# Another order and other engines for the first group in the prologue of an attention and expert kernel

**Trace summary.** One profiled execution on the slowest core, in us unless ns is written; L12 is line 12 of the kernel. 1 busy time (PEld: TensorE's weight loads), 2 busy tenths in 40 slices (PEclk: granted clock), 3 DMA queues, 4 the chain that ended last, 5 costly groups with the idle time before them and its releaser, 6 DMA issues.

```text
span 1453.2 us, 43956 instructions
## 1 busy us (share of the span) xinstructions
PE 1317.9 (91%) x15550; PEld 1081.8 (74%) x15551; DVE 1034.0 (71%) x2252; ACT 919.0 (63%) x1686; POOL 730.5 (50%) x744
## 2 busy tenths in 40 slices
PE   4789999999999998467999999999999999999996
PEld 2566766777767677321788888888888888888885
DVE  5678888888888889698556566566666565656663
ACT  3577777777777776467455565655555555556563
POOL 5455555555555554201356555555555555655553
PEclk9899999999999999755899999999999999999998
DMA  5336555555555545591345444444454444444442
GB/s 180 86 91 164 147 152 152 154 157 147 151 147 150 143 118 147 176 337 56 64 76 83 73 82 75 83 75 83 73 81 78 78 79 75 83 75 81 74 83 37
DMA packets 311458, 161.59 MB, mean 111 GB/s; under 512 B 229504, under 2 KB 290080, under 8 KB 310240
## 3 DMA queue, kind: packets, MB, share of 16 engines
q1 hardware_dynamic: 284000, 120.47, 32.5%
q0 software_dynamic: 27264, 38.41, 16.2%
HBM read 72.28 MB, written 53.23 MB: 86 GB/s over the span
## 4 chain that ended last, share of the span: by engine, by line
PE 51%; DMA 0%; issue 0%; POOL 0%; SPq 0%; ACT 0%; DVE 0%; POOLq 0%
PE pe_h L1365 26%; PE pe_y L1379 26%; DMA rows_in<-xn_rows,idx_st 0%; DMA xe_T<-xe_hl 0%; POOL out_rows L1293 0%; SPq L1263 0%; DVE xe_hl L1421 0%; ACT xe_hl L1316 0%; ACT y_sb L1327 0%; POOL rows_in L1283 0%; DVE idx_st L1409 0%; POOLq L1292 0%; SPq L1259 0%
## 5 line engine op out<-in xcount | busy, mean ns | idle before, releaser
L1365 PE MATMUL pe_h<-xe_T,we_sb 128*128 128x256 f16 x3408 | 420.4, 274 | 13.6 <-DMA xe_T<-xe_hl 13.4
L1379 PE MATMUL pe_y<-we_sb,h_hl 128*128 x3408 | 418.1, 273 | 0.0
L1427 DVE TENSOR_TENSOR sq_sb<-r_sb 128x512 f32<-128x512 f32 x284 | 195.9, 690 | 278.8 <-ACT r_sb L1337 278.8
L1365 PEld LDWEIGHTS pe_h<-xe_T,we_sb 128*128 x3408 | 334.1, 98 | 54.6 <-issue 15.0
L1379 PEld LDWEIGHTS pe_y<-we_sb,h_hl 128*128 128x128 f16 x3408 | 333.5, 98 | 38.6
L1283 POOL DMA_INDIRECT rows_in<-xn_rows,idx_st x142 | 161.1, 1134 | 366.4 <-DVE idx_st L1409 335.3
L1337 ACT ACTIVATE r_sb<-pe_h 128x512 f32<-128x512 f32 x284 | 167.6, 590 | 186.7 <-PE pe_h L1365 186.7
L1293 POOL DMA_INDIRECT out_rows<-y_sb,idx_st x142 | 251.4, 1771 | 57.6 <-issue 42.4
L1430 DVE TENSOR_TENSOR h_hl<-sq_sb,h_hl 128x512 f16<-128x512 f32 x284 | 196.5, 692 | 11.6 <-DVE sq_sb L1427 0.6
L1341 ACT ACTIVATE h_hl<-r_sb 128x512 f16<-128x512 f32 x284 | 179.1, 630 | 9.0
L1327 ACT ACTIVATE y_sb<-pe_y,p_st 128x256 f32<-128x256 f32 x142 | 67.1, 474 | 120.4 <-PE pe_y L1379 111.8
(11 more groups left out here) (160 smaller groups left out, 1873.1 us busy)
## 6 DMA issues: line engine op xcount, KB each, us to landing
wp_raw<-in_w SPq DMA_DIRECT2D x64, 256.0 KB, 4.6
w_split<-wp_s SPq DMA_DIRECT2D x64, 256.0 KB, 4.1
we_sb<-w_split SPq DMA_DIRECT2D x8, 2048.0 KB, 14.9
xg<-in_x SPq DMA_DIRECT2D x16, 512.0 KB, 5.0
cg<-in_ctxT SPq DMA_DIRECT2D x16, 512.0 KB, 5.3
qd<-q_hl SPq DMA_DIRECT2D x128, 64.0 KB, 3.6
out_rows<-x SPq DMA_DIRECT2D x64, 128.0 KB, 4.1
xn_rows<-xn SPq DMA_DIRECT2D x64, 128.0 KB, 1.8
```

The costliest lines, as they stand in the source:

```text
L1365: i = pe.matmul(ps_h[:, c % 2, half * MT:(half + 1) * MT], weights(v, w, ci * F + f * P, P), xT[:, b, a, ci], start=(ci == 0 and w == 0 an ...
L1379: i = pe.matmul(ps_y[:, b, s, 0:D], h_hl[:, c % HR, a, half * MT + s * P:half * MT + (s + 1) * P], weights(v, w, at, D), start=(c == 0 and ...
L1427: dve.tensor_tensor(sq_sb[:, c % 2], r_sb[:, c % 2], r_sb[:, c % 2], ALU.mult).then_inc(sq_done, 1)
```

**Old kernel.**

- time, median of 3 (lowest to highest): 1455.1 us (1452.18 to 1457.31)
- the profiled execution: its time, its span: 1455.0 us, 1453.2 us
- mean granted TensorE clock: 0.958
- busy over the span: TensorE, VectorE, ScalarE, GpSimd: 1317.9, 1034.0, 919.0, 730.5 us
- busy from 0 to 40 us: the same four: 16.14, 21.61, 14.06, 19.25 us
- busy from 80 to 280 us: the same four: 181.58, 171.23, 150.04, 108.48 us

**Computes.**

```python
def attention(query, kv):                 # 64 x 128 x 256
    Q, K, V = heads(query @ Wq.T + bq), heads(kv @ Wk.T + bk), heads(kv @ Wv.T + bv)
    # each token sees 16 places: its own and the 15 before it; places before the start are masked
    scores = einsum('bhsd,bhswd->bhsw', Q, window(K)) / sqrt(16)
    return merge(einsum('bhsw,bhswd->bhsd', softmax(where(mask, scores, -inf)), window(V))) @ Wo.T + bo

x = x + tanh(g_xattn) * attention(layernorm(x), ctx)
# experts: top 2 of 8 by x @ w_g.T, capacity 2560 rows each, h = relu(x @ c_fc)**2, h @ c_proj
x = x + tanh(g_ffn) * experts(layernorm(x))
```

**Patch.** VectorE zeroes the second half of `qd` (`qd[:, 1]`) instead of the first; GpSimd zeroes nothing of it. For the first group VectorE takes the low half of x straight from PSUM (`low_x`), where GpSimd took it from the copy `full`, and ScalarE no longer makes that copy. TensorE makes q, then k, then v (before: k, q, v). The first group's `qd` is written by VectorE in four masked products that cover zeros and rows alike (`masks_of_q`) instead of eight transfers. In VectorE's order the low halves of q, the masked products and the low half of k come ahead of the statistics of the second group. The counts of `qd_in` and `full_done` that others wait for follow.

```diff
+        def fcnt(r, part):
+            return 2 * (r // 4) + (0 if part == 0 else 1)
...
# sync
             load_c(0, 0)
-            sp.wait_ge(qd_zero, 2)
-            heads_of_q(0, 0)
+            sp.wait_ge(qd_zero, 1)
             sp.wait_ge(init_dve, 3)
             shift_v(0, 0)
...
# gpsimd
             rstd_in(0, 0)
-            pool.memset(qd[:, 1], 0.0).then_inc(qd_zero, 1)
             split_c(0, 0)
-            low_part(0, 0, 0)
             rstd_in(0, 4)
...
# scalar
                     act.activation(xT_hl[:, 0], ps_g[:, :, :], ACT.Copy).then_inc(xT_hi, 1)
-                    keep_full(k, r, 0)
+                    if r >= 4:
+                        keep_full(k, r, 0)
...
-                    if r >= 4:
-                        act.wait_ge(qd_in[1 - g], 128 * ((r - 4) // 8 + 1))
+                    if r >= 8:
+                        act.wait_ge(qd_in[1 - g], 128 * (r // 8))
+                    elif r == 4:
+                        act.wait_ge(qd_first, 1)
...
+            prep(0, 0, 1)
             prep(0, 0, 2)
-            prep(0, 0, 1)
             prep(0, 0, 3)
...
# tensor
-            for part in (2, 1, 3):
+            for part in (1, 2, 3):
                 prep(0, 0, part)
...
                 if b == 0:
-                    pe.wait_ge(qd_in[g], 128 * (r // 8 + 1))
+                    if r == 0:
+                        pe.wait_ge(qd_first, 1)
+                    else:
+                        pe.wait_ge(qd_in[g], 128 * (r // 8 + g))
...
# vector
+            def low_x(k, r):
+                dve.wait_ge(xT_hi, gcnt(k, r))
+                dve.tensor_tensor(xT_hl[:, 1], ps_g[:, :, :], xT_hl[:, 0], ALU.subtract).then_inc(xT_lo, 1)
+
+            def masks_of_q(g):
+                dve.wait_ge(q_lo, 1)
+                for v in range(V4):
+                    i = dve.tensor_scalar(qd[:, g, :, :, :, v].rearrange("p a c n s -> p (a c n) s"), q_hl[:, :, :, :].rearrange("p a c (n s) -> p (a c n) s", s=QB),
+                                          vmask[:, v:v + 1], None, ALU.mult)
+                i.then_inc(qd_first, 1)
+
-            dve.memset(qd[:, 0], 0.0).then_inc(qd_zero, 1)
+            dve.memset(qd[:, 1], 0.0).then_inc(qd_zero, 1)
...
             dve.scalar_tensor_tensor(out=w_hl[:, :, 1], in0=w_raw[:, :], scalar=WA, in1=w_hl[:, :, 0], op0=ALU.mult, op1=ALU.subtract).then_inc(init_dve, 1)
+            low_x(0, 0)
             dve.wait_ge(bias_in, 16 * 7)
...
+            low_q(0, 0)
+            masks_of_q(0)
+            low_k(0, 0)
             dve.wait_ge(dve_ln, 2)
             norm_in(0, 4, range(GB))
             dve.wait_ge(dve_ln, 3)
             dve.wait_ge(shift_done, 1)
             aggregate_in(0, 4)
-            low_k(0, 0)
-            low_q(0, 0)
```

More of the change, by code:

```diff
@@ L182, in build_kernel @@
         c_hi, c_lo, xb_done = sem("c_hi"), sem("c_lo"), sem("xb_done")
-        q_ps, q_hi, q_lo, qd_zero = sem("q_ps"), sem("q_hi"), sem("q_lo"), sem("qd_zero")
+        q_ps, q_hi, q_lo, qd_zero, qd_first = sem("q_ps"), sem("q_hi"), sem("q_lo"), sem("qd_zero"), sem("qd_first")
         qd_in = [sem(f"qd_in{i}") for i in range(2)]
@@ L354, in _ @@
                 sp.wait_ge(c_in[g], 16 * (NGROUP // 2))
-                sp.wait_ge(qd_in[g], 128 * (NGROUP // 2))
+                sp.wait_ge(qd_in[g], 128 * (NGROUP // 2 - 1 + g))
         @block.gpsimd
@@ L379, in low_part @@
                 g = (r // 4) % 2
-                pool.wait_ge(full_done, gcnt(k, r, 2) - (1 if part == 0 else 0))
+                pool.wait_ge(full_done, fcnt(r, part))
                 if part == 0:
@@ L587, in prep @@
                         pe.wait_ge(v_hi, gcnt(k, r - 4))
-                        pe.wait_ge(full_done, gcnt(k, r - 4, 2))
+                        pe.wait_ge(full_done, fcnt(r - 4, 3))
                     for c in range(DC):
```

**Predicted.** The prediction took engine waits in the prologue, until 39 us, as what counts: first scores at about 29.3 instead of 38.9 us, 9.6 earlier, nearly all reaching the end, hence 1446 us; range 1441 to 1452 us.

**After the run.** The edit saved 0.6% of the run time.

The changed kernel takes 1445.62 us (median of 6, 1444.46 to 1447.53), the kernel before 1455.04 (median of 6, 1452.18 to 1457.31): a ratio of 0.994, 95% interval 0.9929 to 0.9951, or 9.4 us less. The profiled execution took 1445.45 us at a span of 1443.7, against 1455.0 and 1453.2 before.

What follows compares the result with a forecast made beforehand.

Steps and rivals of the forecast that it cites:

- The wait for the transfers goes: Prologue, first scores: ready at 34.34 us, they waited 4.56 us for transfers building qd; four masked copies replace these.
- q is whole earlier: Prologue, first group: with q made first and its low half on VectorE, q is whole at about 23.2 us, before 28.55.
- TensorE is ready for the scores at about 29 us: Prologue, TensorE after q: the old 5.64 us from start of v to ready for scores, added to q's end at 23.2.
- The masked products cost half of 9.4 us: Prologue, VectorE: four 128x2048 masked copies take half of 9.4 us, ending at 27.9; at full cost the gain is about 5.
- The rival by which the kernel would be slower: Prologue, VectorE: masked copies stretched to some 20 us, low k queued behind, scores near 45 us: 1461 us; slower had chance 0.04.
- Nearly all of it reaches the end: Behind the prologue: softmax steps without slack against a clock pass on nearly all of the 9.6 us, giving 1446 us.

**Why the prediction was right.**

The measured cause: the first scores start 11.3 us earlier (27.59 for 38.90 us), the attention's steps carry that shift on to the routing stage, and a loop there gives 3.1 us of it back; 9.4 us remain at the end, 1445.6 for 1455.0 us. Step by step from the kernel before, the first scores start at 34.07 us with the masked products alone in place of the transfers (4.8 us earlier), at 32.27 when, besides, GpSimd's zeroing is gone, VectorE makes the low half of x, and VectorE's work for the first group comes ahead of the second group's statistics (1.8 more), and at 27.59 with q made first as well (4.7 more). The forecast was 1446. Its mechanism held; that its number met the time so closely is luck, because two errors went opposite ways.

**The wait for the transfers goes.** Right. The forecast took away the 4.56 us for which the first scores waited for the eight transfers that build `qd`, the operand in which q is spread out for the scores. Put back alone, the transfers move the first scores from 27.59 to 33.60 us; taken out alone from the kernel before, they move them from 38.90 to 34.07. So 4.8 to 6.0 of the 11.3 us are theirs.

**q is whole earlier.** Right. The forecast had 23.2 us instead of 28.55; it was 23.53. TensorE's first product no longer waits behind GpSimd's zeroing (start 15.79 for 18.14), and q no longer stands behind k. With the order k, q, v put back alone q was whole at 26.55: 3.0 of the 5.0 us are the order's, the other 2.0 come from the work taken from GpSimd and VectorE's order. The first scores started 4.7 us later in that run than in the changed kernel, but the kernel took only 2.6 us more (1448.2 us): behind its scores the granted clock was 0.85 (32.3 to 39.9 us), where the changed kernel had 0.67 (27.6 to 36.4 us), which gave 1.1 us back; another 1.5 came back before the routing loop, and why is open.

**TensorE is ready for the scores at about 29 us.** This step was mis-sized. The forecast took over the 5.64 us from the start of v to the scores of the trace before; it was 3.91 (23.68 to 27.59). The old v ran behind 3.11 us of idle at a granted clock of 0.60, and took 4.45 us; the new one runs behind 0.30 us at 1.00 and takes 2.78. The run with the old order shows the cause: there TensorE idles for 2.89 us ahead of v, and v takes 4.45 again. With q first, the making of k (2.75 us) fills the time in which ScalarE and VectorE finish q, for which v waits. So a duration was carried over from a stretch at the low clock to one where the gap ahead of it is closed.

**The masked products cost half of 9.4 us.** The size was off in the same direction: 2.75 us for the four, 0.75 each, where the forecast had 4.7. It mattered, since k's low half stands behind them and ended at 27.44 us, just ahead of TensorE's readiness; at 4.7 it would, by an estimate from these rows, have held the scores back to about 29.4 (27.44 + 4.7 - 2.75). The Trainium skill, on the page "VectorE: DVE Perf Modes", section "The perf-mode tier table", gives 693 ns for a `tensor_scalar` of 2048 bf16 elements within SBUF; the trace's 0.75 us, for fp16, agrees to a tenth, though the output here lies in runs of 32 elements. The rival by which the kernel would be slower, products stretched to some 20 us by GpSimd's work or by their short runs, did not come about: the short runs are there and each product took 0.75 us, and GpSimd stood idle from 16.3 to 29.25 us, so no run shows what its work would have done.

**Nearly all of it reaches the end.** Right for the attention: 11.3 us at the first scores, 11.5 when TensorE first transposes softmax weights (36.42 for 47.92), 12.4 at the start of the routing loop (10.8 and 13.5 in two further traces with the same prologue). The spread goes with the granted clock from 80 to 120 us: 0.91 before, 1.00 in the traces with 12.4 and 13.5, 0.96 in the one with 10.8; no run changes that clock alone. Not right for what follows: the loop that builds the routing table took 53.2 us instead of 50.1, because VectorE pauses at ten of its 15 turns; it stands idle for 0.2 us each time, and a turn with the pause takes 3.42 us instead of 3.13. The change does not touch the loop; it lengthens VectorE's program ahead of it, and the loop begins at instruction 1562 instead of 1557. With one instruction taken out there, a wait already passed, the loop took 50.09 us and the kernel 1442.65 (the loop's gain is shown by the trace; the interval of this time overlaps the changed kernel's). With five added to the kernel before, and nothing else, the loop took 53.20 and the kernel 1457.2, 0.17% more than before (interval 0.01 to 0.33%). In eight traces the pause stands in all four whose loop begins at 1562 and in none of the four at 1557 to 1561. That the loop's 3.1 us are lost to the place of VectorE's program is therefore shown; what the engine does in the pause is not seen.

So: forecast shift 9.6 us; measured 11.3 at the scores and 12.4 at the loop, less 3.1 in the loop, 9.3 at the experts' first product.

**What to carry to other kernels.**

When work is moved so that an idle gap of TensorE closes, do not carry over the old durations of the products behind it: here v took 4.38 to 4.45 us behind 2.89 to 3.44 us of idle and 2.78 us behind 0.30. Look further on too, since part of what the clock gave was lost again behind it. When instructions are added or removed, look in the trace at every hardware loop behind them for a wait of "issue" that comes once a turn: here it took back 3.1 of 12.4 us, and one instruction less ended it. And when a forecast meets the time, still compare the milestones: here two errors nearly cancelled.

**What the runs showed of the hardware.**

A loop of 41 VectorE instructions ran its turns without a gap or with a pause of 0.2 us, depending on whether 1561 or 1562 VectorE instructions stood ahead of it in the program; the first five of its 15 turns never paused. The Trainium skill, on the page "Runtime: NRT & Kernel Launch", section "Instruction fetch mechanics", says that instructions are refilled in blocks of 256 and that a taken branch to a target outside the window stalls for a fetch; the window it names is two pages. By that rule a loop of 41 instructions, which touches two blocks at most, need not stall, so the rule does not foretell the pause; no run here shows where a block ends or that a fetch took the 0.2 us.

The granted clock of a stretch needs its matmuls beside it: from 15.80 to 20.50 us the changed kernel's row reads 1.00, yet the first product took 4.99 us for twelve matmuls whose like took 2.75 right after.

```profile
15.80:20.50 4.70, 4.70 (x12) 1.66 (x13) 4.63 (x15) 0.00 (x0) 0.51 (x1) 1.00 1.00 368
20.50:23.60 3.10, 2.88 (x14) 1.08 (x12) 2.18 (x4) 1.46 (x3) 0.00 (x0) 1.00 0.05 19
```
